# Values and late queries of an attention projected beside its first max scores

**Profile.** The page is one execution under the profiler, slowest core; times in us unless marked ns, Lnnn a source line. Parts: engine busy times, 40 slices in busy tenths (PEclk is TensorE's granted clock), DMA queues, the critical chain, the costliest instruction groups (busy, mean ns, idle before and its releaser), DMA issues.

```text
span 7411.6 us, 121340 instructions
## 1 busy us (share of the span) xinstructions
PE 7002.8 (94%) x47488; PEld 2443.1 (33%) x47488; DVE 6213.9 (84%) x11861; ACT 4699.4 (63%) x5759; POOL 222.3 (3%) x89
## 2 busy tenths in 40 slices
PE   6999899999899989999989998999999999899998
PEld 3222362222422236222232224622233222462222
DVE  7999649996799954999679995499967999549996
ACT  2777535777377753577737775357773777436776
POOL 1000000000000000000000000000000000000000
PEclk8999998999799999899989999989998999998999
DMA  5000012000400001100040000210004000020100
GB/s 153 18 18 1 1 34 70 18 18 13 126 18 18 1 1 53 51 18 18 13 126 18 18 1 1 68 36 18 18 13 126 18 18 1 1 87 17 25 12 24
DMA packets 182802, 242.90 MB, mean 33 GB/s; under 512 B 15041, under 2 KB 160449, under 8 KB 182209
## 3 DMA queue, kind: packets, MB, share of 16 engines
q1 hardware_dynamic: 182208, 234.91, 11.5%
HBM read 124.75 MB, written 109.05 MB: 32 GB/s over the span
## 4 chain that ended last, share of the span: by engine, by line
DVE 74%; PE 19%; ACT 3%; issue 3%; DMA 0%; DVEq 0%; SPq 0%; ACTq 0%
DVE pmax L838 67%; PE ps L1114 4%; PE ps L1123 3%; PE ps L1381 3%; ACT work L565 2%; PE ps L1205 2%; PE ps L1148 1%; PE ps L1236 1%; PE ps L1320 1%; PE ps L1301 1%; PE ps L1178 1%; PE ps L1225 1%; DVE st_words L976 1%; DVE mparts L816 1%; DVE mrow L830 1%
## 5 line engine op out<-in xcount | busy, mean ns | idle before, releaser
L838 DVE TENSOR_REDUCE pmax<-ps 128x1 f32<-128x512 f32 x8192 | 5083.7, 683 | 45.7 <-DVE mrow L830 18.9
L565 ACT ACTIVATE work<-ps 128x1024 f32<-128x1024 f32 x4096 | 3995.8, 1021 | 1552.7 <-PE ps L1205 1540.7
L1205 PE MATMUL ps<-work,k 64*128 64x512 bf16 (+1 forms) x16384 | 3194.6, 380 | 6.5 <-ACT work L565 0.6
L1225 PE MATMUL ps<-k,work 64*128 64x512 bf16 x8192 | 2990.6, 401 | 74.0 <-DVE pmax L838 72.0
L1236 PE MATMUL ps<-work 128*32 128x512 f32 x16384 | 2181.9, 605 | 4.8 <-ACT work L565 4.8
L1205 PEld LDWEIGHTS ps<-work,k 64*128 64x128 bf16 (+1 forms) x16384 | 964.2, 94 | 2095.5 <-ACT work L565 1584.0
L1225 PEld LDWEIGHTS ps<-k,work 64*128 64x128 bf16 x8192 | 768.4, 94 | 1476.9 <-DVE pmax L838 1240.4
L1236 PEld LDWEIGHTS ps<-work 128*32 128x32 f32 x16384 | 322.3, 108 | 508.7 <-issue 496.5
L856 DVE RECIPROCAL rden<-ps 128x16 f32<-128x16 f32 x128 | 32.4, 253 | 466.8 <-PE ps L1301 464.9
L774 DVE CAST work<-ps 128x512 bf16<-128x512 f32 x192 | 127.3, 687 | 207.9 <-PE ps L1150 111.5
L1123 PE MATMUL ps<-work,wfc 128*128 128x512 f32 x512 | 223.2, 594 | 10.0 <-ACT work L501 10.0
(11 more groups left out here) (142 smaller groups left out, 3471.4 us busy)
## 6 DMA issues: line engine op xcount, KB each, us to landing
k_lead<-work SPq DMA_DIRECT2D x128, 256.0 KB, 3.0
q_lead<-work SPq DMA_DIRECT2D x128, 256.0 KB, 3.1
k<-k_lead SPq DMA_DIRECT2D x48, 512.0 KB, 6.7
work<-q_lead SPq DMA_DIRECT2D x48, 512.0 KB, 11.8
k_rest<-work SPq DMA_DIRECT2D x64, 256.0 KB, 3.4
q_rest<-work SPq DMA_DIRECT2D x64, 256.0 KB, 2.8
k<-k_rest SPq DMA_DIRECT2D x48, 256.0 KB, 7.7
work<-q_rest SPq DMA_DIRECT2D x48, 256.0 KB, 12.9
```

Of the source, the lines that this page charges most:

```text
L565: act.activation(prob[:, g % 2, 2 * half:2 * half + 2, :], ps[:, E_BANK + 2 * half:E_BANK + 2 * half + 2, :], ACT.Exp)\
L838: ve.tensor_reduce(pmax[:, at:at + 1], ps[:, bank, :], AX.X, ALU.max).then_inc(max_free, 1)
L1205: return pe.matmul(ps[:, E_BANK + 2 * (h % LOW) + h // LOW, :], k6[rows, at_k:at_k + P], q6[rows, at_q:at_q + CH], start=not rest, stop=bo ...
L1225: pe.matmul(ps[:, bank, :], q6[lead_rows(h), at_q:at_q + P], k6[lead_rows(h), at_k:at_k + CH], start=True, stop=True).then_inc(max_ready, 1)
```

**Starting point.**

| what | value |
|---|---|
| measured time, median of 3 | 7419.95 us |
| profiled execution, time | 7413.89 us |
| profiled execution, span | 7411.6 us |
| TensorE busy | 7002.8 us (94%) |
| DVE busy | 6213.9 us (84%) |
| ACT busy | 4699.4 us (63%) |
| max reductions, DVE L838 | 8192, 5083.7 us, 683 ns each |
| DVE in the chain that ended last | 74%, L838 alone 67% |
| first attention: projections begin (first turn of rows) | 45.82 us |
| first attention: first max reduction | 117.07 us |
| first attention: first exponential | 173.50 us |

**Computes.**

```python
def ffn(x):                      # x is layer-normalised first; 16 heads of 16
    q, k, v = heads(Wq, bq), heads(Wk, bk), heads(Wv, bv)
    q_norm = q / jnp.linalg.norm(q, axis=-1, keepdims=True)
    q_scaled = (q_norm + query_embedding[None]) * jax.nn.softplus(temperature)[None]
    attn = jnp.einsum('bhqd,bhkd->bhqk', q_scaled, k) / math.sqrt(hd)
    attn = jax.nn.softmax(attn, axis=-1)
    h = jnp.einsum('bhqk,bhkd->bhqd', attn, v)
    h = h.transpose(0, 2, 1, 3).reshape(Bsz, Nn, C)
    ...                          # gates from h @ Wr.T and h @ Ws.T
    out = h * masked_gates.sum(axis=-1, keepdims=True)
    return out @ Wp.T + bp

x = x + 0.5 * ffn(layernorm(x))
x = x + recurrent(layernorm(x))
x = x + 0.5 * ffn(layernorm(x))
```

**Patch.** Only the keys and the first block of queries are projected ahead of the first max scores. The values and the three later query blocks are projected in 42 steps that lie between pairs of tiles of the ring's first 84 tiles, on all of TensorE, ACT and DVE: a late query block has its four row tiles in steps 0 to 3 of a turn of 12 steps, its squares, sums, guess, refinement and scaling in steps 1 to 9, its turn in step 11 and its three parts in steps 12, 14 and 16, which lie in the next turn; a value tile of 128 rows lies in each of the steps 4 to 10 of a turn, until all 16 are made. The last two parts of the last key block are cut in steps 2 and 4. The keys' parts get a second staging tile, and the banks, the semaphores of stores and loads, and the order of the DMA queue change with it.

```diff
 O_BANK, M_BANK, E_BANK = 0, 1, 4
-XV_BANK, Q_BANK, K_BANK, QT_BANK = 0, 2, 4, 6
+X_BANK, V_BANK, QT_BANK = 0, 0, 6
+K_BANK, Q_BANK = (4, 2, 4, 6), (2, 4, 4, 4)
+Q_STEPS, Q_JOBS = 12, 4
...
 
         xn_t = region(2).rearrange("p (k t) -> p k t", k=KIN)
         xn = region(4).rearrange("p (t d) -> p t d", d=D)
-        PARTS_W = KIN * 3 * CH // 2
         tmp = region(3, 2 * PARTS_W)
-        kst = tmp[:, 0:PARTS_W].bitcast(BF16).rearrange("p (a r t) -> p a r t", a=KIN, r=3)
+        kst = [words.bitcast(BF16).rearrange("p (a r t) -> p a r t", a=KIN, r=3)
+               for words in (tmp[:, 0:PARTS_W], stage_words[:, :])]
         qst = tmp[:, PARTS_W:2 * PARTS_W].bitcast(BF16).rearrange("p (a r t) -> p a r t", a=KIN, r=3)
         qn = st_words[:, 0:2 * CH].rearrange("p (a t) -> p a t", a=2)
...
+        STEPS = (NT + 4 * LEAD) // 2
+
+        def q_step(c):
+
+            return Q_STEPS * (c - 1)
+
+        def value_of(step):
+
+            turn, at = divmod(step, Q_STEPS)
+            t = (Q_STEPS - Q_JOBS - 1) * turn + at - Q_JOBS
+            return t if Q_JOBS <= at < Q_STEPS - 1 and t < KT else None
+
+        def wait_stored(eng, x, kt, c, lead=True, rest=True):
+
+            if lead:
+                eng.wait_ge(lead_stored[x][kt][c % 2], LEAD_OUT * (c // 2 + 1))
+            if rest:
+                eng.wait_ge(rest_stored[x][kt][c % 2], REST_OUT * (c // 2 + 1))
...
+                store_k_lead(0)
+                store_k_rest(0)
+                load_k_lead(0)
+                store_q_lead(0)
+                store_k_lead(1)
+                load_q_lead(0, 1, q_in[0])
+                store_q_rest(0)
+                store_k_rest(1)
+                load_k_lead(1)
+                load_k_rest(0)
+                load_q_rest(0, 1, rest_in)
+                for c in range(2, C):
+                    store_k_lead(c)
+                    load_k_rest(c - 1)
+                    store_k_rest(c)
+                    load_k_lead(c)
+                load_k_rest(C - 1)
+                for c in range(1, C):
+                    store_q_lead(c)
+                    store_q_rest(c)
                     if c == 1:
-                        load_q_lead(0, 1, first_in)
-                        load_q_rest(0, 1, rest_in)
-                    store_k_lead(c)
-                store_k_rest(C - 1)
-                load_k_lead(C - 1)
-                store_q_lead(C - 1)
-                store_q_rest(C - 1)
-                load_k_rest(C - 1)
-                load_q_lead(1, C, q_more_in)
-                load_q_rest(1, C, q_more_in)
+                        load_q_lead(1, 2, q_in[1])
+                        load_q_rest(1, 2, q_more_in)
+                load_q_lead(2, C, q_more_in)
+                load_q_rest(2, C, q_more_in)
                 for x in "kq":
                     for kt in range(KIN):
-                        sp.wait_ge(lead_stored[x][kt], LEAD_OUT * C)
-                        sp.wait_ge(rest_stored[x][kt], REST_OUT * C)
+                        for c in (C - 2, C - 1):
+                            wait_stored(sp, x, kt, c)
...
                 gp.memset(v_all[:, :, :, HD:VE], 1.0).then_inc(v_ones, 1)
-                gp.wait_ge(max_ready, NT // 4)
                 for c in range(C):
 
-                    gp.wait_ge(v_copied, 2 * (c + 1))
+                    gp.wait_ge(v_copied, TPC * (c + 1))
                     rows = v_all[:, c * TPC:(c + 1) * TPC, :, 0:HD]
...
+
+                xt_copy(0)
+                square(0, 0)
+                square(0, 1)
+                norm_guess(0)
+                part("k", 0, 0)
+                xt_copy(1)
+                part("k", 0, 1)
+                part("q", 0, 0)
+                part("k", 0, 2)
+                part("k", 1, 0)
+                xt_copy(2)
+                part("q", 0, 1)
+                part("k", 1, 1)
+                part("q", 0, 2)
+                part("k", 1, 2)
+                part("k", 2, 0)
+                xt_copy(3)
+                part("k", 2, 1)
+                part("k", 2, 2)
+                part("k", 3, 0)
+                act.wait_ge(xn_ready, (s + 1) * C)
+                for step in range(STEPS):
+                    if step == 2:
+                        part("k", 3, 1)
+                    if step == 4:
+                        part("k", 3, 2)
+                    for c in range(1, C):
+                        for a in range(2):
+                            if step == q_step(c) + 2 * a + 1:
+                                square(c, a)
+                        if step == q_step(c) + 6:
+                            norm_guess(c)
+                        for i in range(TRIPLE):
+                            if step == q_step(c) + 12 + 2 * i:
+                                part("q", c, i)
+                    t = value_of(step)
+                    if t is not None:
+                        value(t)
 
                 def exp_unit(g):
                     for half in range(2):
...
+                def square_sums(c, a):
+                    ve.wait_ge(q_sq, 2 * c + a + 1)
+                    last = ve.tensor_reduce(rnorm[:, 0, a * 2 * H:(a + 1) * 2 * H].rearrange("p (t h) -> p t h", t=2),
+                                            heads(qsq[:, a, :], 2), AX.X, ALU.add)
+                    if a == 1:
+                        last.then_inc(q_ss, 1)
+
+                def norm(c):
                     ve.wait_ge(q_rn, c + 1)
                     refine(b, rnorm[:, 1, :], rnorm[:, 0, :], newton[:, :])
                     by_head = rnorm[:, 1, :].rearrange("p (t h) -> p t h", h=H)
                     link(ve.tensor_tensor(by_head, by_head, temp[:, 0:1, :].broadcast_to([P, TPC, H]), ALU.mult), b)
-                    for a in range(2):
-                        if c >= 1:
-                            ve.wait_ge(qt_ps, 2 * c)
-                        scale = rnorm[:, 1, a * 2 * H:(a + 1) * 2 * H].rearrange("p (t h) -> p t h", t=2).unsqueeze(3)\
-                            .broadcast_to([P, 2, H, HD])
-                        ve.tensor_tensor(heads(qn[:, a, :], 2), heads(ps[:, Q_BANK + a, :], 2), scale, ALU.mult)\
-                          .then_inc(q_done, 1)
-                    part("k", c, 0)
+
+                def scaled(c, a):
                     if c >= 1:
-                        part("q", c - 1, 2)
-                    part("k", c, 1)
-                part("q", C - 1, 0)
-                part("k", C - 1, 2)
-                part("q", C - 1, 1)
-                part("q", C - 1, 2)
+                        ve.wait_ge(qt_ps, 2 * c)
+                    scale = rnorm[:, 1, a * 2 * H:(a + 1) * 2 * H].rearrange("p (t h) -> p t h", t=2).unsqueeze(3)\
+                        .broadcast_to([P, 2, H, HD])
+                    ve.tensor_tensor(heads(qn[:, a, :], 2), heads(ps[:, Q_BANK[c] + a, :], 2), scale, ALU.mult)\
+                      .then_inc(q_done, 1)
+
+                square_sums(0, 0)
+                square_sums(0, 1)
+                norm(0)
+                scaled(0, 0)
+                scaled(0, 1)
+                part("k", 0, 0)
+                part("k", 0, 1)
+                part("q", 0, 0)
+                part("k", 0, 2)
+                part("k", 1, 0)
+                part("q", 0, 1)
+                part("k", 1, 1)
+                part("q", 0, 2)
+                part("k", 1, 2)
+                part("k", 2, 0)
+                part("k", 2, 1)
+                part("k", 2, 2)
+                part("k", 3, 0)
+
+                def beside(step):
+
+                    if step == 2:
+                        part("k", 3, 1)
+                    if step == 4:
+                        part("k", 3, 2)
+                    for c in range(1, C):
+                        for a in range(2):
+                            if step == q_step(c) + 3 + 2 * a:
+                                square_sums(c, a)
+                            if step == q_step(c) + 8 + a:
+                                scaled(c, a)
+                        if step == q_step(c) + 7:
+                            norm(c)
+                        for i in range(TRIPLE):
+                            if step == q_step(c) + 12 + 2 * i:
+                                part("q", c, i)
 
                 def split_max(n, step):
 
...
+                    if tile % 2 == 1 and n * NT + tile < 2 * STEPS:
+                        beside((n * NT + tile) // 2)
 
...
+                def query(c, j):
+
+                    a, half = divmod(j, 2)
+                    if j == 0:
+                        pe.wait_ge(xt_sb, 2 * (c + 1))
+                        if c >= 2:
+                            pe.wait_ge(q_done, 2 * c)
+                        if c == 1:
+                            for done in (part_act, part_dve):
+                                pe.wait_ge(done["k"][2], 3)
+                    t = c * TPC + j
+                    out = ps[:, Q_BANK[c] + a, half * D:(half + 1) * D]
+                    for kt in range(KIN):
```

(107 more changed lines are left out.)

**After the run.** Change in run time: +2.4%.

The changed kernel takes 7595.7 us (median of 4 runs, 7594.17 to 7596.95) against 7418.82 us: ratio 1.0237, 95% interval 1.022 to 1.0255. It is 177 us slower; 7320 had been forecast.

What follows compares the result with a forecast made beforehand. TensorE was taken to bound the projections and DVE the first max scores: 34 us less and 21 more, net 13 less an attention, eight times 104, giving 7320 us, with 7265 to 7390 holding it 8 times in 10.

Steps and rivals of the forecast that it cites:

- The first stretch: Projections ahead of the max scores in each attention, set by TensorE: from 71.3 to some 37 us, 34 less.
- The second stretch: Early max tiles with the moved work between them, set by DVE: 51 us of tiles plus 17.6 and 3 to 4.
- The growth over the kernel before: Stretch of first max scores in each attention: 21 us more, from 17.6 of moved DVE work and 3 to 4 added.
- The feared rival: TensorE's clock stays 0.50 beside max scores: 102 against 56 us, about 7515 us; slower by over 0.2% given 0.09.

**Why the prediction was wrong.**

**The main cause is the order of the one DMA queue.** The load of the first chunk's maxima is issued behind the transfers of the last query block, of the second head group and, in the first layer, of x. The change cuts the last query block beside the last max tiles instead of ahead of the first one, so all of these moved behind the moment when the maxima are found. TensorE, which issues the exact scores in turn with further max tiles and so holds up DVE too, waits 202.5 us in eight attentions for this load (28.2 in the first one), where it waited nothing before. With that load alone moved ahead of the last query block's store, the changed kernel fell from 7595.7 to 7431.3 us; moved only ahead of the big loads, to 7458.1.

**The step that failed.** The prediction summed two stretches, the projections and the early max tiles, and took it that the main part starts when the last early tile is done, as in the kernel before. It asked what DVE, TensorE and ACT do beside each other, and never what becomes of the order of transfers when their sources come later. The profile before showed no wait there: the queue had issued everything else by 140.5 us and idled until the row was ready at 165.7. That was 25 us of slack, and the change used up more than that: the last query store now goes out at 160.4 instead of 119.0, and 18 us of issue lie between it and the load of the maxima. The queue is done with all of it at 178.6, 38 us later than before, and the row is ready at 151.0, 15 us earlier; 38 and 15 less the 25 of slack are the 28 us that the row now waits for its load.

The Trainium skill's page "DMA: Bandwidth & Descriptors", section "Queues, rings and completion order", says that descriptors are consumed in ring order on each DMA engine, though a later one may finish its write before an earlier one. The trace agrees with the first part: the 4 KB transfers of the maxima took about 9 us to be of use when issued behind the big loads and under 4 us when issued ahead of them.

**The first stretch was right.** 34 us less were forecast for the projections ahead of the max tiles, from the durations of the moved matmuls; the first max reduction came at 82.4 instead of 117.1 us, 34.7 less.

**The second stretch was too small in the sum.** 72 us were forecast for the early tiles with the work between them: 51 for the tiles, 17.6 for the moved DVE operations, 3 to 4 for waits. It took 79.1 us in the first layer and 88.3 in the third. DVE is busy 71.25 of the 79.1 and waits 7.3 us for TensorE, in steps where a projection lies between two tiles and where TensorE turns the found maxima, where 3 to 4 had been allowed. The rest of the miss is in DVE's own work, a stall of 1.9 us under GpSimd among it.

The growth over the kernel before was forecast too small as well. From the first max reduction to the first exponential the kernel before took 56.4 us in the first attention and 51.9 in the second; the 4.5 us between them are a stall that it had in its first layer alone, told below. With the load of the maxima moved first and GpSimd's addition held back, the same stretch took 80.3 and 82.4 us: 23.9 and 30.5 more, where 21 had been forecast.

**A cost on no list was GpSimd.** The kernel before already paid for it: in its first layer the 8.8 us addition to x fell on the two casts that DVE makes of the first maxima, and they took 4.75 us instead of 0.25.

```profile
152.15 8.81 POOL L468 TENSOR_TENSOR x_res<-x_res,bp 128x4096 f32<-128x4096 f32 x1 [17.93 <-DMA x_res<-in_x]
...
156.32 4.75 DVE L816 CAST mparts<-negm 128x8 bf16<-128x8 f32 x2
```

In its third layer the addition (1155.95 to 1164.76) lay beside nothing but max reductions from PSUM, and cost DVE nothing. The change puts small DVE operations on SBUF between those reductions. One of them took 7.95 us instead of 0.22 in each third-layer attention; holding the addition back gave 31 us (7595.7 to 7564.8). The Trainium skill's page "SBUF — State Buffer", section "SBUF: two separate sides", says that GpSimd and DVE share a port pair as an exclusive lock, held for the whole instruction, against DVE operations with two SBUF inputs or in a two-port mode. By that rule, the trace agrees: the operation with two SBUF inputs stood until 0.1 us after GpSimd was done, while a reduction of one SBUF input just before took its usual 0.22 us under the same addition. The casts have one SBUF input too and were held up, which the rule allows only in the two-port mode; that they ran in it no run shows.

**The feared rival came only in part.** It was that TensorE's granted clock stays at 0.50 beside the max tiles, as before, and the time rises to 7515 us. The clock was 0.88 there on the mean, with TensorE busy 63.7 of the 79.1 us: 1.00 up to 142.0, and 0.52 in the last 19.5 us, when the values were all made and TensorE had less to do.

```profile
82.40:142.00 59.60, 50.57 (x219) 26.91 (x217) 55.12 (x99) 15.19 (x36) 8.75 (x4) 1.00 0.42 133
142.00:161.50 19.50, 13.12 (x35) 3.88 (x35) 16.13 (x31) 1.79 (x3) 0.00 (x0) 0.52 0.16 54
```

Of DVE's 7.3 us of waiting for TensorE, 3.3 lie in those 19.5; how much of them the clock costs was not tried.

**What the idea is worth.** With the load first and the addition held back, the kernel took 7398.6 us, 0.9977 times the kernel before (0.9968 to 0.9987), so 19 us are won where 104 were forecast. In the first attention the stretch ahead of the max tiles is 35.0 us shorter and the next one 23.9 longer, so the first exponential comes 11.1 us earlier than in the kernel before; but its exponentials last 9.2 us longer, since GpSimd's addition, which waits for x there, now meets DVE's casts in the main part (7.49 us for two of them, ACT idle 8.0 us). In the third layer's attention 33.5 us less and 30.5 more leave 3, and 1 is given back. Four times 11.1 - 9.2 + 3 - 1 is 16 of the 19. No run moved the addition out of the way of the first layer's casts.

One small cost was read and not tried apart: behind each attention's last exponentials TensorE stands 8.05 us instead of 6.62 before its next transpose, some 11 us over eight attentions. There it clears its semaphores one by one, and the change has more of them; that this is the reason is only argued.

**What to carry to other kernels.**

Before work is moved later, follow its outputs through every in-order queue, and note what stands behind them there: a queue that shows no wait in the profile may owe that to slack, and the slack is read as the time between its last issue and the next one that has to be prompt (25 us here). A tiny transfer that gates the main part goes ahead of everything whose source is made later. And when DVE work moves among other work, check what GpSimd does at the new time and place, since operations on SBUF that take 0.2 us can take the length of a GpSimd instruction.

**What the runs showed of the hardware.**

- A transfer of 4 KB behind 512 KB loads of the same queue was of use about 9 us after its issue began (12.3 in the third layer), and under 4 us when it stood ahead of them.
- Under a GpSimd float32 addition of 8.8 us, DVE's product of two SBUF inputs (128x64) took 7.95 us and its casts of 128x8 from SBUF up to 7.49 us for two (4.75 in the kernel before); under one of 2.2 us a tensor_scalar of 128x64 took 2.05 us instead of 0.20; reductions from PSUM and one from SBUF kept their times.
- TensorE's clock stood at 0.50 over max tiles alone, at 0.88 on the mean with projections between them (1.00 for 59.6 us, then 0.52 for 19.5), and at 0.50 again in the 26.5 us in which it had nothing to do.
